# Output stage of 15 of 20 node blocks in pieces inside the attention laps, nodes in rising order of degree, exponentials in the bank of the edge parts

## The edit

In each lap but the last, one block whose sums are complete passes through the output computation in pieces: after each step, ScalarE, TensorE and VectorE do one piece. Laps with no block due take an empty one. GpSimd stores the result of the lap before with one indirect transfer a lap; the queue of SyncE loads the 128 rows of `x1`. Fifteen blocks go this way; `stage_output`, now unrolled, takes the last five. The order of the nodes is turned round (rising degree). The exponentials go to the PSUM bank of the edge parts, not to one of their own, and the query of a step is put in place one step later than before. Weights are loaded in `stage_ready` and scaled by alpha and beta once; biases and residuals are added on TensorE by matmuls with the identity. Cut to its core:

```diff
+LAPPED = 15
+NOBODY = WINDOWS + 1
...
+            then(dve.tensor_scalar(rank_f[:], rank_f[:], -1.0, float(NODES_PAD - 1), ALU.mult, ALU.add))
...
# stage_ready: DMA queue
+            sp.dma_start(g.w_o[:], g.Wo.rearrange("(k p) n -> p k n", p=P)).then_inc(d_q, 16)
+            sp.dma_start(g.w_1[:], g.W1.rearrange("(k p) n -> p k n", p=P)).then_inc(d_q, 16)
+            sp.dma_start(g.w_2[:], g.W2.rearrange("(k p) n -> p k n", p=P)).then_inc(d_q, 16)
+            for tile, b, n in ((g.b_o, g.bo, D), (g.b_2, g.b2, D), (g.alpha_s, g.alpha, 1), (g.beta_s, g.beta, 1)):
+                sp.dma_start(tile[:], b.rearrange("(a d) -> a d", a=1).broadcast_to([P, n])).then_inc(d_q, 16)
+            sp.dma_start(g.ln2_gain[:], g.ln2_g).then_inc(d_q, 16)
+            sp.dma_start(g.ln2_shift[:], g.ln2_b).then_inc(d_q, 16)
+            sp.dma_start(g.b1_s[:], g.b1).then_inc(d_q, 16)
...
# stage_ready: VectorE, the block that each lap puts out
+            then(dve.tensor_scalar(late[:], g.node[0:WINDOWS, 0:1], 4.0, None, ALU.mult))
+            then(dve.tensor_tensor(late[:], late[:], after[:], ALU.max))
+            then(dve.tensor_scalar(late[:], late[:], 2.5, None, ALU.add))
+            dve.tensor_scalar(less[:], g.node[0:WINDOWS, 0:1], float(NOBODY), None, ALU.subtract)
+            dve.tensor_scalar(fours[:], g.count512[0:WINDOWS, 0:128], 4.0, None, ALU.mult)
+            dve.memset(g.lap_window[:, 0:2], NOBODY)
...
# stage_attend: DMA queue
+            whole = sp.value_load(g.laps_but_one[0:1, 0:1], min_val=1, max_val=MAX_LAPS)
+            with sp.Fori(0, whole) as t:
+                out = done_window(sp, t + 2)
+                sp.wait_ge(w_pe, t * 4 + 4)
+                sp.dma_start(x1[:], g.x1_rows[bass.ds(out * P, P), :]).then_inc(w_x1, 16)
...
# stage_attend: GpSimd
+            def put(t):
+                pool.wait_ge(w_dve, t * 3 + 3)
+                pool.sem_inc(v_asked_pool, 1)
+                pool.indirect_dma_start(
+                    out=g.out, out_offset=bass.IndirectOffsetOnAxis(ap=to[:], axis=0),
+                    in_=res[:], in_offset=None).then_inc(w_put, 16)
+            with pool.Fori(0, whole) as t:
                 for u in range(RING):
...
+                    step(t, u)
+                    if u == RING - 1:
+                        put(t)
+            for u in range(RING):
+                step(whole, u)
+            pool.wait_ge(w_put, whole * 16)
...
# stage_attend: ScalarE
-                act.activation(ps_x[:, u * SLOTS * HEADS:(u + 1) * SLOTS * HEADS].rearrange("p (s h) -> p s h", s=SLOTS),
+                act.activation(ps_q[:, u, 0, 0:SLOTS * HEADS].rearrange("p (s h) -> p s h", s=SLOTS),
                                score[:, u, 0:SLOTS, :], ACT.Exp).then_inc(v_exp, 1)
...
-                query(u, w)
+                query((u + LEAD) % RING, before)
...
+            def gelu(f):
+                at_f = f % HALF
+                return act.activation(gel[:, f, :], ps_f[:, at_f * P:(at_f + 1) * P], ACT.Gelu, bias=g.b1_s[:, f:f + 1])
+            def normed_out(t):
+                act.wait_ge(w_pe, t * 4 + 4)
+                act.activation(y[:], ps_f[:, 0:D], ACT.Copy)
+                for n in range(2):
+                    act.activation(xn_t[:, n, :], ps_a[:, n * P:(n + 1) * P], ACT.Identity,
+                                   bias=g.ln2_shift[:, n:n + 1], scale=g.ln2_gain[:, n:n + 1])
+                act.activation(both[:], ps_a[:, D:], ACT.Copy).then_inc(w_act, 1)
+            def attention_out(t):
+                act.wait_ge(w_pe, t * 4 + 5)
+                act.activation(att_t[:].rearrange("p a b -> p (a b)"), ps_a[:, 0:D], ACT.Copy)
+                for f in range(HALF):
+                    ins = gelu(f)
+                ins.then_inc(w_act, 1)
+            def deviations(t):
+                act.wait_ge(w_pe, t * 4 + 6)
+                for f in range(HALF, FT):
+                    gelu(f)
+                act.wait_ge(w_dve, t * 3 + 5)
+                act.activation(dev[:], mv[:, :, 1], ACT.Sqrt, bias=eps[:]).then_inc(w_act, 1)
...
+                for u, piece in enumerate((normed_out, attention_out, deviations, None)):
+                    w = step(t * RING + u, t, u, True, w)
+                    if piece:
+                        piece(t)
...
# stage_attend: TensorE
+            def hidden(fs):
+                for f in fs:
+                    at_f = f % HALF
+                    for n in range(2):
+                        mm = pe.matmul(ps_f[:, at_f * P:(at_f + 1) * P], g.w_1[:, n, f * P:(f + 1) * P], xn_t[:, n, :],
+                                       start=(n == 0), stop=(n == 1), skip_group_check=True)
+                return mm
+            def turn_attention(t):
+                pe.wait_ge(w_act, t * 3 + 1)
+                hidden(range(HALF))
+                pe.wait_ge(w_dve, t * 3 + 4)
+                for n in range(2):
+                    mm = pe.transpose(ps_a[:, n * P:(n + 1) * P], att[:, n * P:(n + 1) * P], g.ident[:])
+                mm.then_inc(w_pe, 1)
+            def project(t):
+                pe.wait_ge(w_act, t * 3 + 2)
+                hidden(range(HALF, FT))
+                for n in range(2):
+                    pe.matmul(ps_a[:, D:], att_t[:, n, :], g.w_o[:, n, :], start=(n == 0), stop=False,
+                              skip_group_check=True)
+                pe.matmul(ps_a[:, D:], g.ident[:], g.b_o[:], start=False, stop=False, skip_group_check=True)
+                pe.wait_ge(w_x1, t * 16 + 16)
+                pe.matmul(ps_a[:, D:], g.ident[:], x1[:], start=False, stop=True,
+                          skip_group_check=True).then_inc(w_pe, 1)
+            def output(t):
+                pe.matmul(ps_f[:, 0:D], g.ident[:], g.b_2[:], start=True, stop=False, skip_group_check=True)
+                pe.matmul(ps_f[:, 0:D], g.ident[:], both[:], start=False, stop=False, skip_group_check=True)
+                for f in range(FT):
+                    mm = pe.matmul(ps_f[:, 0:D], gel[:, f, :], g.w_2[:, f, :], start=False, stop=(f == FT - 1),
+                                   skip_group_check=True)
+                return mm
+            def outputs(t):
+                pe.wait_ge(w_act, t * 3 + 3)
+                output(t).then_inc(w_pe, 1)
+            def turn_normed(t):
+                pe.wait_ge(w_dve, t * 3 + 6)
+                pe.matmul(ps_a[:, D:], g.ident[:], x1[:], start=False, stop=True, skip_group_check=True)
+                for n in range(2):
+                    mm = pe.transpose(ps_a[:, n * P:(n + 1) * P], xn[:, n * P:(n + 1) * P], g.ident[:])
+                mm.then_inc(w_pe, 1)
+            pe.wait_ge(v_const, 16)
+            with pe.Fori(0, whole) as t:
+                for u, piece in enumerate((turn_attention, project, outputs, turn_normed)):
+                    step(t * RING + u, u)
+                    piece(t)
...
# stage_attend: VectorE
+            dve.tensor_scalar(g.w_o[:], g.w_o[:], g.alpha_s[:], None, ALU.mult).then_inc(v_const, 1)
+            dve.tensor_scalar(g.b_o[:], g.b_o[:], g.alpha_s[:], None, ALU.mult).then_inc(v_const, 1)
+            dve.tensor_scalar(g.w_2[:], g.w_2[:], g.beta_s[:], None, ALU.mult).then_inc(v_const, 1)
+            dve.tensor_scalar(g.b_2[:], g.b_2[:], g.beta_s[:], None, ALU.mult).then_inc(v_const, 1)
...
+            def divide(t):
+                out = done_window(dve, t + 2)
+                heads = g.acc[:, bass.ds(out, 1), :].rearrange("p a (h d) -> p (a h) d", h=HEADS)
+                dve.wait_ge(v_acc, t * RING + 1)
+                dve.tensor_scalar(den[:], heads[:, :, DH], TINY, None, ALU.max).then_inc(w_link, 1)
+                dve.wait_ge(w_link, t * LINKS + 1)
+                dve.reciprocal(den[:], den[:]).then_inc(w_link, 1)
+                dve.wait_ge(w_link, t * LINKS + 2)
+                dve.scalar_tensor_tensor(att[:].rearrange("p (h d) -> p h d", h=HEADS),
+                                         heads[:, :, 0:DH], g.has[:, bass.ds(out, 1)],
+                                         den[:].rearrange("p (h d) -> p h d", d=1).broadcast_to([P, HEADS, DH]),
+                                         ALU.mult, ALU.mult).then_inc(w_dve, 1)
+            def spread(t):
+                dve.wait_ge(w_pe, t * 4 + 6)
+                dve.bn_stats(stats[:, 0, :], ps_a[:, D:]).then_inc(w_link, 1)
+                dve.wait_ge(w_link, t * LINKS + 3)
+                dve.memset(spare[:], 0.0)
+                dve.bn_aggr(mv[:, 0, :], stats[:, 0, :]).then_inc(w_dve, 1)
+            def norms(t):
+                out = done_window(dve, t)
+                dve.wait_ge(w_act, t * 3 + 3)
+                dve.reciprocal(rstd[:], dev[:]).then_inc(w_link, 1)
+                dve.wait_ge(w_link, t * LINKS + 4)
+                dve.tensor_scalar(xn[:], ps_a[:, D:], mv[:, 0, 0:1], rstd[:, 0:1], ALU.subtract, ALU.mult)
+                dve.wait_ge(w_put, t * 16 + 16)
+                dve.tensor_scalar(res[:], y[:], mv[:, 1, 0:1], rstd[:, 1:2], ALU.subtract, ALU.mult)
```

(215 more changed lines are left out.)

88 lines of the change are left out of this document (48 added, 40 removed).

## The program it belongs to

```python
xn = _layernorm(x, ln1_g, ln1_b)
q, k, v = (xn @ Wq + bq), (xn @ Wk + bk), (xn @ Wv + bv)      # each reshaped to (n, 8, 32)
ep = ef @ We + be
scores = einsum('ehd,ehd->eh', q[dst], k[src] + ep[:, None, :]) * scale * ew[:, None]
ex = exp(scores - segment_max(scores, dst)[dst])
attn = ex / segment_sum(ex, dst)[dst]
out = segment_sum(attn[:, :, None] * v[src], dst).reshape(n, D) @ Wo + bo
x = x + alpha * out
xn = _layernorm(x, ln2_g, ln2_b)
x = x + beta * (gelu(xn @ W1 + b1) @ W2 + b2)                # W1 is 256x1024
# the caller: x = _layernorm(x_in + x)
```

## Baseline

| | |
|---|---|
| time, median of 3 (lowest, highest) | 2775.41 us (2774.46, 2776.86) |
| profiled execution: time, span | 2778.12 us, 2776.4 us |
| attention laps, 1600 to 2000 us: busy of 400 us | PE 225.46, DVE 354.93, ACT 163.38, POOL 302.52; mean granted clock 0.78 |
| output stage, 2580 to 2770 us: busy of 190 us | PE 179.62, DVE 104.99, ACT 128.44, POOL 22.25; granted clock 1.00 |

### Its profile

How to read it: one execution, slowest core, us unless ns; L and a number is a source line. 1 busy time by engine, 2 the same in 40 slices (tenths; PEclk the granted TensorE clock), 3 DMA queues, 4 the chain that set the end, 5 groups by cost and what they waited for, 6 DMA issues and landing times. The chain is left out here.

```text
span 2776.4 us, 40815 instructions
## 1 busy us (share of the span) xinstructions
PE 2060.2 (74%) x9125; PEld 1546.8 (56%) x9126; DVE 2219.0 (80%) x3394; ACT 1511.1 (54%) x4899; POOL 1641.5 (59%) x1849
## 2 busy tenths in 40 slices
PE   1599999999999999939942555555555555555898
PEld 0477777778777787713312444444444444444776
DVE  6488888888888888855545888888888888888555
ACT  0587788788788788713313443434343434343666
POOL 4366666666666666532226777777777777775011
PEclk8799999999999999959976777777777777777999
DMA  2522222222222232258958777777777777775000
GB/s 97 169 83 84 82 82 84 81 84 84 82 84 82 82 84 83 78 100 250 256 158 237 202 202 201 201 202 202 202 202 200 201 203 201 202 202 146 10 13 15
DMA packets 157716, 382.66 MB, mean 138 GB/s; under 512 B 47715, under 2 KB 62435, under 8 KB 157443
## 3 DMA queue, kind: packets, MB, share of 16 engines
q0 software_dynamic: 101968, 313.67, 40.5%
q1 hardware_dynamic: 55458, 57.41, 7.6%
q10 hardware_dynamic: 272, 11.42, 1.2%
HBM read 356.99 MB, written 36.80 MB: 142 GB/s over the span
## 5 line engine op out<-in xcount | busy, mean ns | idle before, releaser
L1503 PE MATMUL ps_sum<-kv_e,ident 128*128 128x264 f32 x1536 | 565.3, 545 | 513.5 <-DVE kv_e L1558 513.5
L1396 POOL DMA_INDIRECT kv_e<-kv_rows,edge x768 | 726.7, 946 | 240.9 <-issue 231.2
L449 ACT ACTIVATE vsh<-feat,rec_a 128x256 f32<-128x256 f32 x1980 | 806.5, 495 | 21.7 <-DMA feat<-in_x_rows,idx 21.7
L417 POOL DMA_INDIRECT feat<-in_x_rows,idx x668 | 673.9, 1009 | 237.7 <-issue 236.2
L1503 PEld LDWEIGHTS ps_sum<-kv_e,ident 128*128 128x128 f32 x1536 | 420.0, 280 | 658.7 <-DVE kv_e L1558 553.3
L496 PE MATMUL ps_a<-msg,hot 128*128 128x257 f32 x1312 | 408.8, 393 | 0.0
L498 PE MATMUL ps_a<-msg,hot 128*128 128x256 f32 x1312 | 390.6, 379 | 0.0
L1525 DVE TENSOR_TENSOR kv_e<-kv_e,ps_query 128x2048 f32<-128x2048 f32 x96 | 219.7, 2288 | 129.7 <-DMA kv_e<-kv_rows,edge 129.7
L500 PE MATMUL ps_a<-msg,hot 128*128 128x192 f32 x1312 | 320.0, 325 | 0.0
L1455 ACT ACTIVATE ps_exp<-score 128x64 f32<-128x64 f32 x96 | 21.9, 228 | 539.5 <-DVE score L1548 539.5
L498 PEld LDWEIGHTS ps_a<-msg,hot 128*128 128x128 f32 x1312 | 248.6, 190 | 36.1
(11 more groups left out here) (344 smaller groups left out, 2937.0 us busy)
## 6 DMA issues: line engine op xcount, KB each, us to landing
ef<-in_ef_t SPq DMA_DIRECT2D x84, 256.0 KB, 4.5
kv_e<-kv_rows,edge POOLq DMA_INDIRECT x768, 3.7
rows_e<-in_ef_t ACTq DMA_DIRECT2D x1, 11152.0 KB, 42.6
rows_e<-rows SPq DMA_DIRECT2D x41, 272.0 KB, 3.4
feat<-in_x_rows,idx POOLq DMA_INDIRECT x668, 2.8
kv_rows<-kv SPq DMA_DIRECT2D x20, 260.0 KB, 2.5
xw<-in_x_rows SPq DMA_DIRECT2D x22, 128.0 KB, 2.7
emb<-in_emb_t SPq DMA_DIRECT2D x166, 16.0 KB
```

The costliest lines, as they stand in the source:

```text
L417: pool.indirect_dma_start(out=feat[:, u, c, 0, :, :].rearrange("p a b -> p (a b)"), out_offset=None, in_=g.x_rows, in_offset=bass.Indirect ...
L449: ins = act.activation(vsh[:, u % TURN, c, j, :, :], feat[:, u % TURN, c, 0, :, :], ACT.Copy, scale=rec_a[:, u % 2, c, 1 + j:2 + j])
L1396: pool.indirect_dma_start(out=kv[:, u, s, :], out_offset=None, in_=g.kv_rows, in_offset=bass.IndirectOffsetOnAxis(ap=edge[:, u, s, DH + 1: ...
L1503: mm = pe.matmul(out, g.ident[:], kv[:, u, s, D:], start=(s == 0), stop=False, skip_group_check=True)
```

## Timing with the edit

Run time went down by 4.1%.

The changed kernel takes 2660.47 us (median of 4, 2659.46 to 2661.34) against 2775.56 us for the kernel before, a ratio of 0.9585, 95% interval 0.9568 to 0.9602: 115 us faster. The forecast was 2690 us, 2664 to 2730.

A forecast was written before the change was run, and what follows sets the result against it. GpSimd's gather issue was taken to bound the laps, VectorE close behind, with a serial output chain after them. 2775 - 142 (blocks) + 53 (longer laps) + 5 (setup) = 2691 us; predicted 2690 us, between 2664 and 2730.

The forecast's parts named there:

- Fifteen blocks at 9.49 us leave the end, 142 us: Output stage after the laps: a serial chain over ScalarE, TensorE and VectorE, 9.49 us a block; removing fifteen saves 142 us.
- GpSimd sets the pace, and one more transfer costs it 1.25 us a lap: Attention laps: GpSimd issues a gather every 1.25 us, 45 us a lap; one more transfer in 23 laps adds 29 us.
- VectorE is nearly level with GpSimd, each sometimes waits for the other, and the lap becomes 47.3 us: Attention laps: added VectorE work just fills its 4.3 us slack; a lap takes 47.3 instead of 45 us, 53 us in all.
- More setup before the laps, 5 us: Before the attention laps: more setup costs about 5 us.
- The way to a slower kernel, VectorE waiting for TensorE's second matrix and table loads delaying the exponentials: Attention laps: these waits add 6.5 us a lap, the gain is gone, about 2782 us; chance of slower 0.05.

## Review

### Why the gain was right in kind and larger than forecast

The main cause of the 115 us is that 15 blocks left a serial tail and their work fitted into the idle time of TensorE, ScalarE and VectorE under a loop whose pace is GpSimd's issue of gathers. The tail fell by 147.5 us, and the laps grew by 23 x 1.40 = 32.2 us, nearly all of it the one store a lap that GpSimd issues. With that store on another queue, in a fixed place, a lap was 45.06 us again, and the whole kernel took 2629.46 us, 0.9486 of the kernel before where the change makes 0.9585.

- **Fifteen blocks at 9.49 us leave the end, 142 us: right, a little small.** Measured 147.5 us. The five blocks left take some 9.30 us each, which gives 5 x 0.19, about 1 us. The other 4 us come from the ends of the stage: from the last block's first GELU table load to the end of the span it was 15.0 us (2761.36 to 2776.4) and is 13.0 us (2646.48 to 2659.5), and the rest is at its start.
- **GpSimd sets the pace, and one more transfer costs it 1.25 us a lap: right.** The store took 997 ns and some 0.30 us to the next issue, 1.30 us of the 1.40 us by which a lap grew; the run without it gave 1.37 us back.
- **VectorE is nearly level with GpSimd, each sometimes waits for the other, and the lap becomes 47.3 us: the step that failed.** By the forecast's own terms GpSimd alone needed 45 + 1.25 = 46.25 us; the other 1.05 us a lap, 24 us over 23 laps, stood for the two engines' waiting on each other, and no row gave it a size. It did not come: the lap was 46.43 us, and 23 x 0.9 makes 21 us of the 30 us error. Two things were wrong behind it. The forecast put 3.4 us of operations on VectorE and 1 to 2 us of register loads and waits on top. VectorE's need, the lap without the waits for rows, rose from 40.7 to 44.2 us, by 3.5 us, which is what the operations' own durations add up to (3.51 us); its busy time, in which operations that overlap count once, rose by 2.9 us (39.96 to 42.83 us, from the shares of 400 us). So the 1 to 2 us did not show. And the forecast set the sum against a slack of 4.3 us, that of the old lap; GpSimd's store had widened the lap, and with it the slack, by 1.40 us. So 2.2 us a lap were left (42.6 us in 19.4 laps). The experiments bear it out: 1.74 us more on VectorE in every lap cost nothing (0.959), 3.48 us cost 0.95 us a lap.
- **More setup before the laps, 5 us: wrong, it cost nothing that shows.** From GpSimd's clearing of the block sums (`acc`), ahead of the attention stage, to VectorE's first key addition it was 52.8 us before and 52.4 us after. Putting the weight loads back where they were changed nothing (2657.31 us in one run, 0.958): they delay the first gathers there as much as they delay the stage before in their new place. The other parts of the setup were not tried by themselves.
- **The way to a slower kernel, VectorE waiting for TensorE's second matrix and table loads delaying the exponentials: did not happen.** (The 2782 us that the forecast gave for it leave out its own 5 us of setup.) ScalarE does make six table loads a lap, 1283 ns each. But the waits that the trace of the changed kernel lists for VectorE, 1600 to 2500 us (engine, line, waited for: us in total, times, longest us), have no such one, and GpSimd's largest is its own issue:

```profile
ACT ps_query L1533 <- DVE score L1738: 282.9, 78, 6.6
...
POOL kv_e L1455 <- issue: 175.2, 575, 0.3
DVE kv_e L1715 <- DMA kv_e<-kv_rows,edge: 42.6, 32, 2.0
...
POOL kv_e L1455 <- PE ps_sum L1620: 8.5, 28, 0.3
DVE kv_e L1722 <- issue: 5.8, 19, 0.3
...
DVE att L1760 <- DVE den L1758: 3.1, 19, 0.2
```

VectorE waits for gathered rows, for its own reciprocal, and a little at the lap's start, and for neither TensorE nor ScalarE. All 78 exponentials of the stretch found ScalarE waiting for VectorE's scores (first line), so its table loads, which were done before that, delayed none of them. The 0.3 us for which GpSimd is listed as waiting for TensorE are as long as any gap between two of its transfers. TensorE's clock does not explain the lap's length: with the store off GpSimd its mean granted clock in 1600 to 2000 us was 0.86, where the changed kernel has 0.85, and the lap was 45.06 us in place of 46.43.

The other two parts of the change, the order of the nodes and the place of the exponentials, are there to make room for the pieces. They cost nothing that shows: the number of steps stayed 96, and the multiplication that reads the exponentials took 1214 ns, 1215 before. They were not tried by themselves.

The Trainium skill, in "DMA: Bandwidth & Descriptors", section "Issuing engine by pattern", gives indirect transfers to GpSimd and plain stores to SyncE. This case agrees: all gathers and the scattered store are GpSimd's, and in the one run that had the store on SyncE's queue it wrote to a fixed place.

### What to carry to other kernels

Where one engine's issue sets a loop's pace, count what a change adds to that engine alone, and take the others' additions as free until they exceed the wait that the trace shows for them; a lengthening of the loop by the pacing engine widens that slack too. Don't charge both for being close: two runs that add known work to the second engine tell where its slack ends. A serial tail can be moved into such a loop for the price of what it adds to the pacing engine, as long as the other engines' waits hold the rest; here 15 blocks saved 147.5 us and cost 32.2 us.

### What the runs showed of the hardware

A GpSimd transfer took longer beside VectorE's scaling of weights. In the changed kernel's trace, at the start of the attention stage (start us, us, engine, line, operation):

```profile
1460.87 1.68 POOL L1435 DMA_INDIRECT edge<-rows_e,at  x1 [6.32 <-ACT at L1498]
...
1461.15 1.28 DVE L1706 TENSOR_SCALAR w<-w,beta 128x2048 f32<-128x2048 f32 x1
...
1465.58 0.96 POOL L1455 DMA_INDIRECT kv_e<-kv_rows,edge  x1 [3.03 <-DMA edge<-rows_e,at]
```

The gather of edge rows took 1.68 us, where such a gather takes 0.95 us in the laps, while VectorE scaled the weights in SBUF, f32, with one input tensor. With the loads put back, the scaling came later: the same gather of edge rows took 0.97 us, and the first gather of keys, now beside the scaling, 1.49 us. The Trainium skill, in "SBUF — State Buffer", section "Who interferes with whom", says that VectorE in its two-port mode and GpSimd block each other for a whole instruction. The two long transfers agree with that; that the scaling ran in that mode is not shown, and no run here took the scaling away alone.

A change of the activation table cost its load and little more at three of the six loads of a lap. ScalarE in the changed kernel:

```profile
2016.55 0.38 ACT L1570 ACTIVATE att_t<-ps_att 128x256 f32<-128x256 f32 x1
2016.94 1.28 ACT L1556 ACT_TABLE_LOAD   x1
2018.24 0.37 ACT L1556 ACTIVATE gel<-ps_ff,b 128x128 f32<-128x128 f32 x1
```

`att_t` ends at 2016.93 us and the first GELU starts at 2018.24, 1.31 us later. The Trainium skill, in "ScalarE: Activation LUTs", section "What ACT_TABLE_LOAD costs", gives 2.66 us for every switch, load and drain; at this place in the trace it is half of that, and the measurement decides. It is so at three of a lap's six loads, those ahead of GELUs and of the square root: in 1600 to 2500 us ScalarE is idle for 2.2 us in all before these 60 loads, and for 0.7 us before the operations that follow them. At the two loads ahead of exponentials it waits for the scores in any case, which would hide a longer change. Before the load at the start of a lap it is idle for 1.9 us each (35.8 us at 19 loads, ended by issue); what that is, no run shows.
